# Down's weights cast to fp16 from DRAM to DRAM ahead of Down, and weight loads not held back for the hidden forms

### Which function is being tuned?

```python
xn = _layernorm(x)                                   # x: (4, 2048, 4096) f32
gate = silu(einsum('bsd,od->bso', xn, gate_w) * gate_s)     # gate_w: (11008, 4096) int32, -127..127
up   = einsum('bsd,od->bso', xn, up_w) * up_s               # up_w:   (11008, 4096) int32
ffn  = einsum('bsd,od->bso', gate * up, down_w) * down_s    # down_w: (4096, 11008) int32
attn = einsum('bsi,oi->bso', xn, weight) + bias             # weight: (4096, 4096) f32
return x + attn + ffn
```

### What was edited?

A DRAM tensor `dwh` of the shape of `dw` in fp16 is added. From unit 6 on, behind the weight loads of each unit, GpSimd's queue gets one of 64 DMAs that converts a 64th of `dw` (128 rows of 5504 int32, 2.8 MB) into `dwh` (1.4 MB); the last is issued with the loads of unit 69, and gate and up have 86 units. Down's weight loads then read `dwh`, once all 64 have landed, and the wait for the loads of the hidden forms is gone.

```diff
+NCAST = 4 * DTP
...
+    dwh = nc.dram_tensor("dwh", [DTP, 2, 128, 2, JH, 128], F16, kind="Internal").ap()
...
+    s_dwh = sem("s_dwh")
...
-                    src = dw[d, t][:, :, KC0[c]:KC0[c] + KC[c], :].rearrange("p h k m -> p h (k m)")
+                    src = dwh[d, t][:, :, KC0[c]:KC0[c] + KC[c], :].rearrange("p h k m -> p h (k m)")
...
             for u in range(3, NU):
-
-                if u >= U_DN + 2 and (u - U_DN) % DTP == 2:
-                    g.wait_ge(s_hld[6], 16 * ((u - U_DN) // DTP + 1))
+                if u == U_DN:
+
+                    g.wait_ge(s_dwh, 16 * NCAST)
 
                 g.wait_ge(s_mm, MM[u - 3, "P2"])
                 g.wait_ge(s_sum, SM[u - 3, "S4"])
...
                 g.wait_ge(s_mm, MM[u - 3, "P4"])
                 w_load(u, 1)
+
+                q = u - 6
+                if 0 <= q < NCAST:
+                    src, dst = (z[q // 4, q // 2 % 2][:, q % 2].rearrange("p k m -> p (k m)") for z in (dw, dwh))
+                    g.dma_start(dst, src).then_inc(s_dwh, 16)
```

### Where does the old version spend its time?

One profiled execution on the slowest core, in us unless ns is written; L12 is line 12 of the kernel. 1 busy time (PEld: TensorE's weight loads), 2 busy tenths in 40 slices (PEclk: granted clock), 3 DMA queues, 4 the chain that ended last, 5 costly groups with the idle time before them and its releaser, 6 DMA issues.

```text
span 3610.1 us, 41687 instructions; the slowest of 8 cores (3595.5 to 3610.1 us)
## 1 busy us (share of the span) xinstructions
PE 3553.0 (98%) x16378; PEld 1603.2 (44%) x16378; DVE 1507.3 (42%) x1869; ACT 309.3 (9%) x452; POOL 209.8 (6%) x352
## 2 busy tenths in 40 slices
PE   6999999999999999999999999999999999999999
PEld 2444444444444444444444444444444444444444
DVE  5533333333333333333333334334354454454555
ACT  3111111111111111111111110000000000000000
POOL 1000000000000000000000000000000000000000
PEclk9999999999999999999999999999999999999999
DMA  9655655555556556555655568775999899899896
GB/s 149 111 109 104 113 105 110 104 102 104 109 107 111 105 107 107 100 109 104 113 106 110 103 117 195 177 173 115 245 215 220 210 220 219 210 217 215 209 227 167
DMA packets 151487, 528.31 MB, mean 146 GB/s; under 512 B 9088, under 2 KB 56064, under 8 KB 121600
## 3 DMA queue, kind: packets, MB, share of 16 engines
q0 software_dynamic: 72640, 312.50, 53.8%
q10 hardware_dynamic: 35120, 134.23, 10.9%
q1 hardware_dynamic: 43536, 78.93, 6.5%
HBM read 731.53 MB, written 106.56 MB: 232 GB/s over the span
## 4 chain that ended last, share of the span: by engine, by line
PE 94%; DMA 4%; issue 1%; DVE 1%; POOL 0%; ACT 0%; DVEq 0%; SPq 0%; POOLq 0%; ACTq 0%
PE ps L312 94%; DMA wraw<-dw 2%; DMA xform<-xf 1%; DMA xform<-hfd 1%; POOL xform L241 0%; DVE xform L448 0%; DVE ph L586 0%; DVE xform L455 0%; DVE wsum L394 0%; DVE xform L507 0%; PE ps L382 0%; ACT ph L642 0%; DVE wraw L399 0%; DVE wsum L406 0%; PE ps L299 0%
## 5 line engine op out<-in xcount | busy, mean ns | idle before, releaser
L312 PE MATMUL ps<-xform,wraw 128*128 128x512 f16 x9270 | 2062.7, 380 | 19.1 <-DVE ph L586 15.4
L312 PE MATMUL ps<-xform,wsum 128*128 128x512 f16 x6960 | 1558.4, 379 | 7.1 <-DVE wsum L394 5.5
L312 PEld LDWEIGHTS ps<-xform,wraw 128*128 128x128 f16 x9270 | 908.6, 98 | 1120.2 <-issue 32.4
L312 PEld LDWEIGHTS ps<-xform,wsum 128*128 128x128 f16 x6960 | 681.3, 98 | 830.7 <-issue 11.5
L465 DVE TENSOR_TENSOR ph<-ps,ph 128x512 f32<-128x512 f32 x86 | 59.5, 692 | 1121.5 <-PE ps L312 1121.5
L586 DVE SCALAR_TENSOR_TENSOR ph<-ps,scl_sb,ph 128x512 f32<-128x512 f32 x192 | 144.1, 751 | 157.4 <-PE ps L312 156.1
L394 DVE TENSOR_TENSOR wsum<-wraw 128x2048 f16<-128x2048 f16 (+2 forms) x166 | 179.6, 1082 | 20.6 <-DMA wraw<-dw 20.6
L399 DVE TENSOR_TENSOR wraw<-wraw 128x2048 f16<-128x2048 f16 (+2 forms) x166 | 179.9, 1084 | 0.0
L413 DVE TENSOR_TENSOR wsum<-wraw,wsum 128x2048 f16<-128x2048 f16 (+2 forms) x166 | 179.5, 1082 | 0.3 <-DVE wsum L406 0.2
L406 DVE TENSOR_TENSOR wsum<-wsum,wraw 128x2048 f16<-128x2048 f16 (+2 forms) x166 | 179.5, 1081 | 0.0
L258 POOL DMA_DIRECT2D wraw<-dw x128 | 89.8, 702 | 1001.1 <-PE ps L312 898.3
(11 more groups left out here) (51 smaller groups left out, 501.2 us busy)
## 6 DMA issues: line engine op xcount, KB each, us to landing
wraw<-gp POOLq DMA_DIRECT2D x86, 1024.0 KB, 11.0
wraw<-up POOLq DMA_DIRECT2D x86, 1024.0 KB, 9.4
wraw<-dw POOLq DMA_DIRECT2D x96, 704.0 KB, 12.2
yac<-ph ACTq DMA_DIRECT2D x48, 1024.0 KB, 14.7
ph<-yac ACTq DMA_DIRECT2D x48, 1024.0 KB, 9.6
hfd<-ph SPq DMA_DIRECT2D x43, 896.0 KB, 11.1
wraw<-wt POOLq DMA_DIRECT2D x32, 1024.0 KB, 12.1
xform<-hfd SPq DMA_DIRECT2D x21, 1408.0 KB, 16.2
```

The lines of the kernel that those rows point to most:

```text
L312: i = t.matmul(out, lhs(k), xg(f, k, 1) if u < U_DN else hg(c, f, k, 1), start=(start and k == 0), stop=(k == n - 1), skip_group_check=True)
```

### How fast was the old version?

| | us |
|---|---|
| median of 3 runs | 3639.01 |
| lowest and highest | 3610.55, 4007.18 |
| profiled execution | 3611.7 |
| span of its slowest core | 3610.1 |
| PE busy | 3553.0 (98%) |
| DVE busy | 1507.3 (42%) |
| ACT busy | 309.3 (9%) |
| POOL busy | 209.8 (6%) |

### What did the forecast say?

PE was taken to bound the kernel. 3611.7 + 109 (DRAM excess) - 25 (weights' lead) - 23 (Down) = 3673, plus a little for PE's clock: 3680 us forecast, between 3585 and 3850 us.

### Faster or slower?

Slower: a run takes 4.8% more time than it did.

| | before | after |
|---|---|---|
| median, us | 3633.68 (4 runs) | 3804.01 (4 runs) |
| lowest, us | 3610.55 | 3791.71 |
| ratio, with its 95% interval | | 1.048 (1.040 to 1.056) |
| slowest core's span in the profile, us | 3610.1 | 3810.0 |
| first load of hidden forms for Down, over the cores, us | 2521.4 to 2522.8 | 2708.8 to 2746.7 |

The kernel is 4.8% slower. All of the loss lies before Down: every core reaches it 186 to 224 us later (200 us on average), and then needs 14.7 us less on average.

What follows compares the result with a forecast made beforehand.

Steps and rivals of the forecast that it cites:

- PE bounds gate and up: Gate and up: PE busy for all 1000 us of 1100:2100 at full clock; a unit of 112 products takes about 23.9 us.
- the engines' work just fits, at 22.5 us per unit: Gate and up, DMA engines per unit: weights 12.7 us, hidden forms 1.3 us, new cast 8.5 us, together 22.5 us.
- 8.5 us for a cast: Gate and up: engine time for one cast's 2.82 MB read, if its write is hidden.
- DRAM traffic gives the limit: Gate and up: DRAM must move 8.9 MB per unit; at 347 GB/s a unit lasts 25.6 us, 1.7 us over.
- 109: Gate and up: predicted us added over 64 units by the 1.7 us excess per unit, before the weights' lead is subtracted.
- the 371 GB/s needed: Gate and up: DRAM rate needed to move 8.9 MB per unit, more than either queue showed.
- the weights' lead: Gate and up: weights run about one unit ahead, estimated at 25 us, absorbing that part of the loss once.
- weights would come late: Gate and up: DRAM traffic over its limit uses up the weights' lead of about 25 us; 109 us before that lead.
- PE's clock costs a few us: PE's clock when it stalls adds a little more, taking the sum from 3673 to 3680 us.
- Down gains 23 us: Down: fp16 loads and their earlier issue end most of PE's idle time and clock loss, about 23 us less.
- the waits of 15.4 us: Down, kernel before: PE's waits behind DVE's first accumulation of a stage, which stands in order behind sums whose weights are late.

### Why was the prediction right in direction and too small?

**The cause.** The 64 casts from DRAM to DRAM overfill the DMA engines in gate and up. With them a unit (112 matmuls, with its weight loads and its cast) lasts 27.5 to 28.0 us, depending on the core, and not 24.2 us; every core reaches Down 186 to 224 us late, and the kernel is 4.8% slower (1.040 to 1.056). With the casts alone, Down left as it was, the delay was 163 to 185 us. With the same source bytes read and converted in the same units but written to SBUF, six of eight cores had no delay, and PE never idled from 500 to 1500 us. With half as many casts no core had any.

**That PE bounds gate and up, and the engines' work just fits, at 22.5 us per unit:** the first half held for the kernel before (1000 of 1000 us busy) and for the run without the write; the second half failed. The sum took 8.5 us for a cast, the rate at which weights are read when there is room, with the write hidden. In the packet records of the kernel after, from 500 to 1500 us on core 4, a cast's packet takes 1.46 us on average, so a cast takes 128 x 1.46 / 16 = 11.7 us of the 16 engines. The packets of the weights went from 0.79 us (kernel before, core 7) to 0.90 us, which makes 14.4 us per unit and not 12.7, and the store takes 1.6 us and not 1.3. Together that is 27.7 us of engine time, and the unit lasts 27.5 us. The cast alone breaks the sum: 11.7 us with the other terms as predicted are 25.7 us, more than the 24.2 us of PE. The cast is the term that was mis-sized.

**That DRAM traffic gives the limit, 8.9 MB per unit at 347 GB/s, 1.7 us too much per unit:** the excess is 3.3 to 3.8 us, about 3.6 us on average and some 230 us in 64 units, and not 109. Measured, 8.9 MB in 27.5 us are 323 GB/s, under the 347. That the DRAM set the pace is not shown. The 347 GB/s was no rate of the DRAM either: it is bytes over packet time of a queue of small stores that moved 5% of the engines' time in a stretch where DMA was at 0.58. That it lay below the 371 GB/s needed, and so gave the right sign, was in part luck. The Trainium skill (HBM Reference, Specifications) gives about 358 GB/s per core when both cores of a domain stream; by that figure, as an estimate, a unit would last 24.8 us. The measurement, a mix of reads and writes on all eight cores, lies 10% below it, and it decides.

**That the weights' lead absorbs about 25 us once:** 3.6 us in 64 units less 25 us are 205 us, near the mean of the delays, 200 us. Why the slowest core had 224 us is only in part known. It did 533 matmuls from 90 to 230 us at a granted clock of 0.81, where six cores did 643 to 650, about 24 us; but core 5 did 533 too and was 204 us late. From 1500 to 1950 us the slowest core fell back once more, with 1777 matmuls at a granted clock of 0.90, where core 5 did 1877 at 0.92.

**That weights would come late:** what came late first was the store of the hidden forms, 100.6 us and not 11.1 us. Stored in rows of 7 KB instead of 1 KB it landed in 17.5 us, and then the weights were late, and the whole kernel took about the same time (3786 to 3802 us). The prediction's wait was the wrong one by name, and the sum did not depend on it.

**That PE's clock costs a few us:** in the slowest core's first 1860 us, 129 us are idle PE and some 95 us are PE at a mean granted clock of 0.93. While the DMA engines are full (1.01 from 500 to 1500 us), this is no cost on top of the 3.6 us per unit: a slower PE fills part of the time for which it would have waited.

**That Down gains 23 us:** it gained 14.7 us as the mean of the cores and 24.1 us between the two slowest cores; the waits of 15.4 us are gone and the DMA share of Down fell from 0.91 to 0.62. Leaving out the wait for the hidden forms has no part in it by itself: alone it gave 1.0006 (0.996 to 1.005), with 14.4 us of waits for forms in place of those for DVE. That the gain needs fp16 loads is not shown: fp16 loads with that wait kept were not run, and with int32 loads and the wait, behind the casts, one core needed 1066.0 us for Down, about as little as with fp16 loads (1063.3 to 1069.3 us). There the cores entered Down up to 22 us apart and PE waited at most 5.7 us in it, so part of the waits may depend on how the cores stand to each other.

**What stays open.** That the write makes the difference rests on one run, which also cut its transfers in other pieces and put them ahead of the weight loads. How it does so is open. Either the traffic of the two cores that share a DRAM domain passes what it can give, and packets of casts and weights grow longer by it, or a packet from DRAM to DRAM is held up by its own write, and the engines are full because of that. The path itself is not slower when a packet meets no hindrance: the shortest hundredth of the casts' packets takes 0.83 us for 22 KB read, 26.5 GB/s per engine, and that of the weights 0.62 us for 16 KB, 26.3 GB/s. In favour of the second, with half of the casts, with DMA at 0.82 to 0.87 and 280 GB/s of DRAM traffic on average, their packets still took 1.42 to 1.55 us. It does not decide: each cast fills the engines for some 14 us, and the casts of all cores begin within 3 us of each other in the cores' own spans, so two cores of a pair may well have cast at the same moment. A run in which only one core of each pair casts would tell; it was not made.

### What carries over to other kernels?

Work moved to an "idle" DMA stretch has to be priced at the rate that holds when the stretch is full, both reads and writes counted and all cores running; here a share of 0.58 left room for a read of 2.8 MB per unit, but not for its 1.4 MB write as well. A price taken from loads into SBUF was too low for a transfer from DRAM to DRAM: 8.5 us against 11.7 us. The price has a threshold: 32 casts delayed no core, 64 cost 163 to 224 us, so do as many as fit and no more, but ask whether the half that fits still pays. When engines are full, the wait that shows need not be the cause: here, once the late store was mended, PE waited for late weights in its place, and nearly all of the time stayed.

### What did the runs show of the hardware?

- A store in packets of 1 KB on one queue beside full casts on another landed in 100.6 us, in packets of 7 KB in 17.5 us, at the same number of bytes. The Trainium skill (DMA: Bandwidth & Descriptors, Queues, rings and completion order) says that each engine takes packets from its queues in turn; by that rule many small packets each wait for large ones, and the two runs agree.
- All 16 engines were busy in two runs whose DRAM traffic differed little: 323 GB/s per core with writes of casts (DMA at 1.01, PE stalled), 309 GB/s without (DMA at 0.96, no stall).
- With the engines full, a packet of weights (16 KB read from DRAM, 8 KB written to SBUF) took 0.90 us on average and one of a cast (22 KB read, 11 KB written to DRAM) 1.46 us; where there was room the weights' took 0.79 us.
- The granted clock dropped on a pair of cores for one stretch without PE being idle in it: 0.81 from 90 to 230 us on cores 4 and 5 of the kernel after, where the first cast is issued at 191.7 us, and 0.93 from 90 to 500 us on cores 2 and 3 of the run that converted the same bytes into SBUF. The other cores had 1.00 there. Each drop cost its cores 24 to 28 us.
